# Four softmax exponentials on ScalarE moved from behind the gelu of slot 12 to behind the gelu of slot 11

### Which function is being tuned?

```python
def _L0_xattn_ref(q, k, v, Wq, Wk, Wv):
    qp = relu(einsum('bnd,od->bno', q, Wq))      # k and v likewise
    ...
    E = NORM * einsum('bqhd,bkhd->bhqk', qh, kh)
    A = softmax(E, axis=-1)
    out = einsum('bhqk,bkhd->bqhd', A, vh)
    ...
def _L0_ffn_ref(x, router_w, up_w, down_w):
    routing_weights = softmax(x @ router_w)      # E = 8, K = 4
    topk_weights, topk_indices = top_k(routing_weights, K)
    topk_weights = topk_weights / sum(topk_weights)
    h = gelu(einsum('bsd,edh->bseh', x, up_w))   # H = 512, tanh form
    expert_outputs = einsum('bseh,ehd->bsed', h, down_w)
    ...                                          # weighted sum of the four
x = x + _L0_xattn_ref(_layernorm(x), ctx, ctx, Wq, Wk, Wv)
x = x + _L0_ffn_ref(_layernorm(x), router_w, up_w, down_w)
```

### What does the change do?

The four exponentials of a group's pairs are issued on ScalarE in slot 11 (`EXP - 1`) behind that slot's gelu, where they were issued in slot 12 (`EXP`). Everything else keeps its place, the list `ACT_HI`, which leaves out slot 12, among it.

```diff
             def back(g, odd, slot, beside):
-                if slot == EXP:
+                if slot == EXP - 1:
                     for r in range(PAIRS):
                         act.wait_ge(shifted, PAIRS * g + r + 1)
                         nc.scalar.activation(probs[:, r, :, :], probs[:, r, :, :], ACT.Exp, scale=NORM).then_inc(exp_done, 1)
```

### What did one profiled run look like?

One profiled execution on the slowest core, in us unless ns is written; L12 is line 12 of the kernel. 1 busy time (PEld: TensorE's weight loads), 2 busy tenths in 40 slices (PEclk: granted clock), 3 DMA queues, 4 the chain that ended last, 5 costly groups with the idle time before them and its releaser, 6 DMA issues.

```text
span 1208.7 us, 18678 instructions
## 1 busy us (share of the span) xinstructions
PE 1109.9 (92%) x5987; PEld 916.4 (76%) x5987; DVE 953.7 (79%) x1945; ACT 687.7 (57%) x1109; POOL 695.0 (57%) x550
## 2 busy tenths in 40 slices
PE   3466999999999999999999999999999999999997
PEld 2355878787887887888787788878778877878875
DVE  6455787887879788788978878887887888788776
ACT  3123666565565656566665655656565565656564
POOL 4015465674747566474756647475664747465684
PEclk9977999999999999999999999999999999999999
DMA  8554253524336362433626143362624245250000
GB/s 202 57 55 42 37 61 44 46 33 50 40 49 57 45 49 32 49 39 51 55 45 56 29 49 35 55 52 45 61 28 48 34 54 50 45 44 9 1 9 9
DMA packets 132911, 55.95 MB, mean 46 GB/s; under 512 B 86224, under 2 KB 131664, under 8 KB 132816
## 3 DMA queue, kind: packets, MB, share of 16 engines
q1 hardware_dynamic: 132432, 54.23, 38.2%
q0 software_dynamic: 384, 0.53, 0.4%
HBM read 12.78 MB, written 4.19 MB: 14 GB/s over the span
## 4 chain that ended last, share of the span: by engine, by line
PE 56%; DVE 27%; issue 9%; SPq 4%; ACT 2%; DMA 1%; POOL 1%; DVEq 0%; POOLq 0%
PE p_m L941 9%; PE p_u L844 6%; DVE h_lo L821 6%; PE p_y L844 6%; PE p_u L846 5%; PE p_u L845 5%; PE p_y L846 5%; PE p_y L845 5%; PE p_s L923 4%; PE p_s L907 4%; DVE prod L796 3%; SPq L321 3%; DVE h_hi L818 3%; DVE probs L719 3%; DVE xn L640 2%
## 5 line engine op out<-in xcount | busy, mean ns | idle before, releaser
L490 POOL TENSOR_TENSOR h_lo<-h_full,h_hi 128x512 fp32r<-128x512 f32 x256 | 344.7, 1352 | 296.1 <-DVE h_hi L818 274.1
L568 ACT ACTIVATE h_full<-p_u 128x512 f32<-128x512 f32 x512 | 306.7, 599 | 327.5 <-PE p_u L846 317.0
L821 DVE TENSOR_TENSOR h_lo<-h_full,h_hi 128x512 fp32r<-128x512 f32 x256 | 242.0, 951 | 69.2 <-ACT h_hi L573 65.7
L844 PE MATMUL p_u<-x_hi,up_hi 128*128 128x512 f32 x512 | 217.4, 425 | 0.0
L844 PE MATMUL p_y<-h_hi,dn_hi 128*128 128x512 f32 x512 | 205.4, 401 | 11.4 <-DVE h_lo L821 9.9
L846 PE MATMUL p_u<-x_hi,up_lo 128*128 128x512 f32 x512 | 202.6, 396 | 0.0
L845 PE MATMUL p_u<-x_lo,up_hi 128*128 128x512 f32 x512 | 201.9, 394 | 0.0
L846 PE MATMUL p_y<-h_hi,dn_lo 128*128 128x512 f32 x512 | 201.6, 394 | 0.0
L845 PE MATMUL p_y<-h_lo,dn_hi 128*128 128x512 f32 x512 | 201.0, 392 | 0.0
L818 DVE CAST h_hi<-h_full 128x512 fp32r<-128x512 f32 x272 | 130.4, 483 | 28.2 <-ACT h_full L568 24.0
L573 ACT ACTIVATE h_hi<-p_u 128x512 fp32r<-128x512 f32 x240 | 143.0, 596 | 0.0
(11 more groups left out here) (131 smaller groups left out, 1583.0 us busy)
## 6 DMA issues: line engine op xcount, KB each, us to landing
k_rows<-k_hi SPq DMA_DIRECT2D x128, 64.0 KB
k_rows<-k_lo SPq DMA_DIRECT2D x128, 64.0 KB
q_rows<-q_hi SPq DMA_DIRECT2D x124, 64.0 KB
q_rows<-q_lo SPq DMA_DIRECT2D x124, 64.0 KB
c_in<-in_ctx_dram SPq DMA_DIRECT2D x16, 256.0 KB, 8.8
x_in<-in_x_dram SPq DMA_DIRECT2D x16, 256.0 KB, 9.1
v_rows<-v_sb SPq DMA_DIRECT2D x64, 64.0 KB, 5.7
out_dram<-c_in SPq DMA_DIRECT2D x16, 256.0 KB, 7.2
```

Of the source, the lines that this page charges most:

```text
L490: nc.gpsimd.tensor_tensor(h_lo[:, slot % NH, :], h_full[:, slot % NH, :], f32(h_hi[:, slot % NH, :]), ALU.subtract).then_inc(h_lo_pool, 1)
L568: nc.scalar.activation(h_full[:, slot % NH, :], p_u[:, slot % 2, :], ACT.Gelu_apprx_tanh).then_inc(h_full_ready, 1)
L821: nc.vector.tensor_tensor(h_lo[:, slot % NH, :], h_full[:, slot % NH, :], f32(h_hi[:, slot % NH, :]), ALU.subtract).then_inc(h_lo_dve, 1)
L844: nc.tensor.matmul(out, lhs_hi, rhs_hi, start=start, stop=False)
```

### How fast was the old version?

| | |
|---|---|
| time, median of 3 (lowest to highest) | 1211.15 us (1210.08 to 1215.58) |
| profiled execution: its time / its span | 1210.5 us / 1208.7 us |
| mean granted clock of PE | 0.985 |
| busy: PE, VectorE, ScalarE, GpSimd | 92%, 79%, 57%, 57% |
| chain that ended last: PE, VectorE, issue, ScalarE | 56%, 27%, 9%, 2% |
| VectorE `h_lo` (L821), 256 of them, mean | 0.951 us |
| PE waits for `probs` of L534 | 6.3 us in 15 times |
| from one group's exponentials to the next (548.39 to 618.44 us) | 70.05 us |

### Did it help?

Slower: a run takes 3.9% more time than it did.

The changed kernel takes 1.039 times the time of the kernel before (95% interval 1.034 to 1.044): 1259.64 us in the profiled execution and 1261.24 us in another, against a median of 1211.25 us before (1210.08 to 1215.58), 48 to 49 us more.

The account below looks back on a forecast made before the run. PE and VectorE were taken to pace each other, with PE busy nearly throughout. Fifteen groups at 3.85 us made 58 us, cut to 3.5 a group, 53 us, giving 1264 us, range 1245 to 1281.

Parts of the forecast that it names:

- ScalarE's block of two loads and four exponentials at 6.46 us: ScalarE, behind slot 11's gelu: load 1.28, exponentials 3.90, load back 1.28 us, delaying the end of slot 12's gelu to 554.05.
- The copy for pair 0 was to start 3.85 us later: VectorE, slot 12: cast held until 554.05, copy at 557.35 in place of 553.50, PE's transposes of pair 1 equally late.
- PE's up matmul was to come 2.3 us later: PE, slot 14: the up matmul waits 2.3 us for slot 12's gelu, inside the copy's delay and not added.
- Later waits were to give some back: Each of fifteen groups: later waits may return a few tenths, leaving 3.5 us a group, 53 us in place of 58.
- The earlier exponentials were to gain at most 0.4 us a group: PE's wait for the exponentials: they come 1.4 us earlier, gaining at most 0.4 us a group, swallowed by the following wait.
- The strongest case for no loss, 1205 us: Down matmuls' lag absorbs the gelu, VectorE catches up, only 6.3 us of waits go; chances 0.02 faster, 0.03 the same.

### Why the prediction came out right

**Main cause.** The exponentials with their two table loads, moved one slot earlier, make the gelu of slot 12 start 5.75 us later (6.53 in place of 0.78 us after the end of the gelu of slot 11), and VectorE's slot 12 stands behind that gelu: cast, low part, residual, normalisation and the copy of the transposed exponentials of pair 0, for which PE's transposes of pair 1 wait. They start 3.34 us later in each group, the group lasts 73.41 us in place of 70.06, and fifteen groups make 50 us; the span grew by 49.2. With the residual, the normalisation and the copy put ahead of the cast, the changed kernel's groups last 71.34 us at full clock. With VectorE alone held in the unchanged kernel, until the third exponential, the groups at full clock last 71.91 us, 1.85 more, for a copy that starts 1.87 us later.

**The prediction put ScalarE's block of two loads and four exponentials at 6.46 us, with the gelu behind it done 7.06 us after the gelu of slot 11.** It held. After the change the two loads and the exponentials run from 565.41 to 571.90 with no gap over 0.02, and VectorE's cast starts 7.16 us after the gelu of slot 11. The Trainium skill, "ScalarE: Activation LUTs", section "What ACT_TABLE_LOAD costs", gives about 2.66 us for every switch, a load of 1283 ns and a drain of some 1380 ns; the load agrees to the nanosecond (1283 in the trace), but no drain is to be seen: the first exponential starts at 566.70, 1.29 us after its load began. The measurement decides, and the sum rightly took 1.28.

**The copy for pair 0 was to start 3.85 us later: right mechanism, size too large by 0.51.** It started 3.34 us later. This is the term that was mis-sized. From cast to copy 3.3 us were allowed for; it took 2.69, and the cast started 0.10 late. The prediction took off 0.7 us for a low part that had been slow beside GpSimd (1.66 us). It fell to 0.69, by 0.97, and the four normalisations, which were not thought of, fell from 1.49 to 1.11. The Trainium skill, "SBUF — State Buffer", section "SBUF: two separate sides", says that VectorE and GpSimd share a pair of ports, and that an instruction which takes the pair (a GpSimd one, or a VectorE one with two inputs in SBUF or in a 2-port mode) holds it to its end while the other waits. The traces agree with it: both instructions shortened where no GpSimd work ran beside them, and to the same 0.69 and 1.11 in the unchanged kernel with VectorE held. With the normalisations moved ahead of the cast, where GpSimd's low part and addition run beside them, the four took 2.69 us in the unchanged kernel and 2.68 in the changed one.

**PE's up matmul was to come 2.3 us later, inside the rest and not added.** It came 2.46 us later (7.18 against 4.72), and it was right not to add it. The page shows 42.4 us of waits on it, the largest of PE, but that is where PE happened to stand first. Holding this matmul alone in the unchanged kernel, to 1.77 us of wait, cost 0.81 us a group at full clock (with the groups at low clock, the run took 24 us more). The delays of PE and of VectorE are not added: they meet at the transposes of pair 1, and the later one counts. With VectorE's work ahead of the cast in both kernels, though, the change still costs 2.10 us a group by PE's wait, so mending VectorE's order alone could not have rescued it: that kernel took 1251.69 us.

**Later waits were to give some back, so that 3.5 us of the 3.85 stay in a group.** None gave back: the transposes are 3.34 us late and the group 3.35 us longer. This step was wrong. It happened to take off 0.35 where the term before it was too large by 0.51, so the forecast of 53 us came as near as it did to the 48 to 49 measured partly by luck; without this step it would have been 58.

**The earlier exponentials were to gain at most 0.4 us a group, swallowed by the wait that follows.** So it was. PE's waits for the exponentials, 6.3 us in 15 times, are gone, and the transposes of pair 0 start 3.35 us after the gelu of slot 11 in place of 3.90. PE then meets the wait of 2.80 us.

**The strongest case for no loss, 1205 us: the down matmuls' lag absorbs the late gelu, and VectorE makes up the time.** It did not happen. The down matmuls' lag of three slots does cover the late gelu (PE's waits for `h_lo` at them are 10.0 us against 9.9), but the up matmul two slots behind and VectorE's own order do not.

### What carries over to other kernels?

When work moves on an in-order engine that is mostly idle, price the result that now stands behind it: list who needs it, and what else stands behind it in the queues of those who wait. Waits of two engines for one late result overlap; follow each to the point where they meet and take the later, and do not take the largest row in the table of waits for the whole cause. Here the gain, under one per cent, lay elsewhere: with VectorE's independent work of slot 12 put ahead of the cast, the kernel before took 0.9916 of its time (0.9885 to 0.9947).

### What did the hardware show beside that?

A pause of PE can cost more than its length by TensorE's clock. In every group of the trace before, PE ran at 1.00 of its 2.4 GHz; in the runs that had pauses of 1.8 to 3.1 us in the attention part the granted clock fell to 0.50 (1.2 GHz) right behind some or all of them. With VectorE held in the unchanged kernel until the third exponential, a group with a low stretch (0.52 over 6.5 us) lasted 75.15 us and one without 71.91. With VectorE held until the fourth, every group had one (0.55 over 6 us and 0.51 over the next 5 in one of them), and the run took 101 us more where the copy's delay itself explains 42 (15 x 2.82). The Trainium skill, "TensorE: Matmul & The Clock Gate", section "Part 1: The HAM clock gate (the "warmup" mystery)", names the same two levels, with the lower one behind idle time; the traces agree. Where PE waits for another engine in that stretch anyway, the low clock can be free: in the profiled execution of the changed kernel every second group has one, and lasts 73.41 us against 73.43. Why the pause drops the clock in one group and not in the next was not settled.
